# GpSimd's order at the two layers' ends, and the order of the work between the layers, in a two-layer transformer kernel

**Trace summary.** How to read it: one execution, slowest core, us unless ns; L and a number is a source line. 1 busy time by engine, 2 the same in 40 slices (tenths; PEclk the granted TensorE clock), 3 DMA queues, 4 the chain that set the end, 5 groups by cost and what they waited for, 6 DMA issues and landing times.

```text
span 173.9 us, 5014 instructions
## 1 busy us (share of the span) xinstructions
PE 156.9 (90%) x1814; PEld 128.9 (74%) x1814; DVE 116.7 (67%) x309; ACT 118.4 (68%) x236; POOL 93.9 (54%) x258
## 2 busy tenths in 40 slices
PE   7998989999999789698897889999999899889993
PEld 5576668878787577597786878878787687589893
DVE  7669778879787954366148687987988675255122
ACT  3359888789887758663688266978997677862420
POOL 8546558888627775847688253475644054451000
PEclk9999999999999999999999699999999999999999
DMA  5936634126306000045000002430330000001101
GB/s 146 294 134 181 254 99 109 29 77 176 89 16 204 0 6 0 0 124 199 0 0 2 4 0 58 124 89 22 102 104 4 0 4 0 4 0 36 34 20 52
DMA packets 10134, 12.15 MB, mean 70 GB/s; under 512 B 878, under 2 KB 9718, under 8 KB 10110
## 3 DMA queue, kind: packets, MB, share of 16 engines
q1 hardware_dynamic: 9790, 11.76, 22.9%
q10 hardware_dynamic: 320, 0.07, 0.2%
HBM read 11.01 MB, written 0.81 MB: 68 GB/s over the span
## 4 chain that ended last, share of the span: by engine, by line
PE 56%; DVE 14%; POOL 12%; issue 7%; ACT 6%; DMA 2%; SPq 1%; POOLq 0%; DVEq 0%; ACTq 0%
DVE nm L780 9%; PE S L1007 9%; PE bank L1139 8%; PE bank L1075 7%; PE S L1121 6%; PE bank L1104 4%; PE bank L1059 4%; PE bank L973 3%; PE bank L952 3%; PE bank L987 3%; DMA raw_q<-in_w_qkv 2%; PE bank L963 2%; POOL HS L404 2%; PE bank L1090 2%; ACT HS L475 2%
## 5 line engine op out<-in xcount | busy, mean ns | idle before, releaser
L780 DVE TENSOR_REDUCE nm<-S 128x8 f32<-128x1024 f32 x32 | 38.9, 1219 | 1.7 <-PE S L998 1.2
L523 ACT ACTIVATE Pr<-S 128x1024 f32<-128x1024 f32 x32 | 32.9, 1027 | 6.4 <-PE S L1007 5.7
L404 POOL TENSOR_TENSOR HS<-hf,HS 128x128 fp32r<-128x128 f32 x28 | 13.1, 466 | 39.7 <-ACT HS L475 39.6
L1007 PE MATMUL S<-Q2T,KT 32*128 32x128 f32 x256 | 21.1, 281 | 3.2 <-DVE nm L780 3.1
L1007 PEld LDWEIGHTS S<-Q2T,KT 32*128 32x128 f32 x256 | 17.0, 185 | 9.3 <-ACT Pr L523 5.9
L1139 PE MATMUL bank<-w,GE 128*128 128x144 f32 (+1 forms) x160 | 23.6, 301 | 0.2 <-DVE tmp L813 0.2
L1121 PE MATMUL S<-HTM,w 128*128 128x512 f32 x80 | 22.5, 411 | 0.0
L1139 PEld LDWEIGHTS bank<-w,GE 128*128 128x128 f32 (+1 forms) x160 | 21.7, 199 | 0.7 <-DVE tmp L813 0.4
L998 PE MATMUL S<-KT,Q1T 27*128 27x128 f32 x256 | 19.8, 283 | 0.0
L388 POOL TENSOR_TENSOR rstd<-veps,mhalf 128x1 f32<-128x1 f32 x32 | 17.7, 552 | 2.7
L963 PE MATMUL bank<-wq,HT 128*128 128x432 f32 x64 | 16.6, 380 | 1.6 <-ACT HT L481 1.6
(11 more groups left out here) (108 smaller groups left out, 329.9 us busy)
## 6 DMA issues: line engine op xcount, KB each, us to landing
MOD<-ada_scratch SPq DMA_DIRECT2D x12, 432.0 KB, 3.6
MOD<-ada_scratch SPq DMA_DIRECT2D x2, 864.0 KB, 6.5
wada<-in_w_ada SPq DMA_DIRECT2D x4, 216.0 KB, 4.3
raw<-in_w_fc SPq DMA_DIRECT2D x2, 288.0 KB
w<-in_w_fc SPq DMA_DIRECT2D x2, 288.0 KB
out_x<-X SPq DMA_DIRECT2D x8, 72.0 KB, 1.6
raw_q<-in_w_qkv SPq DMA_DIRECT2D x2, 216.0 KB
X<-in_x SPq DMA_DIRECT2D x1, 360.0 KB, 4.9
```

Of the source, the lines that this page charges most:

```text
L404: nc.gpsimd.tensor_tensor(hs[:, LO_A:LO_A + P], h[:, 0:P], hs[:, 0:P].bitcast(F32), ALU.subtract)
L523: nc.scalar.activation(Pr[:, half * HALF:(half + 1) * HALF], S2[:], ACT.Exp, scale=SCALE).then_inc(exp_done[half], 1)
L780: nc.vector.tensor_reduce(nm[:, n % 2, half * H // 2:(half + 1) * H // 2], s1_bank(b, half)[:].rearrange("p (h t) -> p h t", t=T), AX.X, A ...
L1007: last = nc.tensor.matmul(S2[:, k * BANK + g * T:k * BANK + (g + 1) * T], KT[r, n % 3, c], Q2T[r, c], start=True, stop=True)
```

**Old kernel.**

| what | value |
|---|---|
| median of 3 runs (lowest, highest) | 176.16 us (174.91, 176.57) |
| the profiled execution: its time, its span | 175.77 us, 173.9 us |
| busy share of the span: PE, ScalarE, VectorE, GpSimd | 90%, 68%, 67%, 54% |
| granted clock of TensorE, 94 to 98 us and 98 to 102 us | 0.81 and 0.77; 1.00 in every other window asked for (82 to 114, 150 to 174) |
| ScalarE's two copies of the second fc1 weight (L467, L469) | 0.73 and 0.72 us, at 87.55 and 91.29 us |
| VectorE's two instructions for its low part (L758, L761) | 0.89 and 0.87 us, at 88.31 and 92.04 us |
| GpSimd's shift (L395) at 88.37 us, while L758 ran; the same instruction at 83.37 us | 0.96 us; 0.27 us |

**Task.**

```python
# x: (8, 128, 144), 16 heads of 9 channels; two layers of this, each with its own weights
ada = silu(c) @ W_ada + b_ada
shift_msa, scale_msa, gate_msa, shift_mlp, scale_mlp, gate_mlp = split(ada, 6)
h = layernorm(x) * (1 + scale_msa) + shift_msa
q, k, v = heads(h @ W_qkv + b_qkv)
x = x + gate_msa * (softmax(q @ k.T / 3) @ v @ W_proj + b_proj)
h = layernorm(x) * (1 + scale_mlp) + shift_mlp
x = x + gate_mlp * (gelu(h @ W_fc1 + b_fc1) @ W_fc2 + b_fc2)
```

**Modification.** On GpSimd: the residual of batch 6 goes ahead of the low part of norm 13 in slot 8; the last third of the second qkv weight's split moves from slot 8 to slot 9, behind the inverse deviation of norm 14; the memset of GE's last tile moves from slot 6 to the start. Between the layers: the second fc1 weight is loaded when batch 7's K is evacuated, and split by ScalarE and VectorE before `between`'s gelus and attention preparation rather than in among them; one fc1 tile moves ahead of each qkv; T of h of batch 2 goes ahead of T of K of batch 1; the exponential's table is loaded at the end of `between`; the first half of the first maxima goes ahead of the evacuation of K. fc2 of batch 5 (GB + 1) takes bank b7 in place of b4 and goes ahead of T of Q2 of batch 0, behind the wait for the evacuation of Q.

```diff
--- before.py
+++ after.py
@@ -185,7 +185,7 @@
         x2_done = sem("x2_done")
 
         def fc2_bank(l, b):
-            return b7 if b % 2 and (l == L - 1 or b < GB) else b4
+            return b7 if b % 2 and (l == L - 1 or b < GB + 2) else b4
 
         def ht_bank(q):
             return {1: fc1_bank[3], 2: b4}.get(q, b5)
@@ -330,9 +330,10 @@
                         load_mod2(l, b - 3)
                     if b == 5 and l + 1 < L:
                         load_qkv(l + 1)
+                    if b == B - 1 and l + 1 < L:
+                        load_fc1(l + 1)
                 if l + 1 < L:
                     load_mod1(l + 1)
-                    load_fc1(l + 1)
                     load_proj(l + 1)
             for b in range(B):
                 sp.wait_ge(x2_done, B * (L - 1) + b + 1)
@@ -415,21 +416,25 @@
                     inv_std(q0 + q)
                     if q < B:
                         modulate(q0 + q, l, q)
+                if i == LAST and l + 1 < L:
+                    low_weights(l + 1, 2, raw_q, wq, 3 * C, wq_hi, wq_ready)
                 if i == LAST:
                     add_residual(n - 2, i - 2)
-                for q in norms(i):
+                for q in norms(i)[0:1]:
                     low_part(q0 + q)
-                if 0 <= i - 2 < B - 1:
+                if i == B:
                     add_residual(n - 2, i - 2)
-                if 6 <= i < 9 and l + 1 < L:
+                for q in norms(i)[1:]:
+                    low_part(q0 + q)
+                if 0 <= i - 2 < B - 2:
+                    add_residual(n - 2, i - 2)
+                if 6 <= i < 8 and l + 1 < L:
                     low_weights(l + 1, i - 6, raw_q, wq, 3 * C, wq_hi, wq_ready)
                 if l == 0 and i in FC1_PIECES:
                     if i == 1:
                         pool.wait_ge(const_in, 16)
                     part, first, end = FC1_PIECES[i]
                     low_weights(0, part, raw_1, w1[:, 0, :, :], MT * P, w1_hi, w1_ready, first, end)
-                if l == 0 and i == 6:
-                    nc.gpsimd.memset(GE[:, :, MT - 1, :], 1.0).then_inc(pool_cleared, 1)
 
             nc.gpsimd.memset(mhalf[:], -0.5).then_inc(mhalf_set, 1)
             for l in range(L):
@@ -442,6 +447,7 @@
             low_weights_first()
             inv_std(1)
             inv_std(2)
+            nc.gpsimd.memset(GE[:, :, MT - 1, :], 1.0).then_inc(pool_cleared, 1)
             low_part(2)
             slot(0, 0)
             for l in range(L):
@@ -563,8 +569,6 @@
                     exp_half(n0, 0)
                 if 0 <= i + 1 < B and k_on_scalar(i + 1):
                     evac_kt(n0 + i + 1)
-                if l > 0 and i == 0:
-                    evac_q1(n0 + 1)
                 for q in transposes(i)[0:1] if not late_transposes(i) else []:
                     if q < B:
                         evac_ht(q0 + q, n0 + q)
@@ -573,10 +577,8 @@
                 if i == LAST:
                     gelu(NG * l, 0, 0)
                     gelu(NG * l, 0, 1)
-                if 0 <= i + 1 < B and (l == 0 or i > 0):
+                if 0 <= i + 1 < B:
                     evac_q1(n0 + i + 1)
-                if l > 0 and i == 0:
-                    nc.scalar.activation(table[:], mhalf[:], ACT.Exp)
                 if i in (6, 7) and l + 1 < L:
                     if i == 6:
                         act.wait_ge(qkv_done, n0 + B)
@@ -618,19 +620,18 @@
                 q0, n0, gg = 2 * B * l, B * l, NG * l - 1
                 high_part(q0)
                 gelu(gg, 1, 0)
+                gelu(gg, 1, 1)
                 evac_ht(q0, n0)
-                gelu(gg, 1, 1)
+                gelu(gg, 1, 2)
                 split_qkv(n0)
-                gelu(gg, 1, 2)
                 high_part(q0 + 1)
+                gelu(gg, 1, 3)
                 evac_q1(n0)
-                high_weights(0, l, raw_1, w1[:, l, :, :], MT * P, raw_1_in, w1_hi)
                 evac_ht(q0 + 1, n0 + 1)
-                gelu(gg, 1, 3)
                 gelu(gg, 1, 4)
                 split_qkv(n0 + 1)
                 high_part(q0 + 2)
-                high_weights(1, l, raw_1, w1[:, l, :, :], MT * P, raw_1_in, w1_hi)
+                nc.scalar.activation(table[:], mhalf[:], ACT.Exp)
 
             nc.scalar.dma_start(cT[:, 0, :], cond_t[0:P, :]).then_inc(cond_in, 16)
             act.wait_ge(cleared, 1)
@@ -674,9 +675,13 @@
                 q0, n0 = 2 * B * l + B, B * l
                 gelu(NG * l, 0, 3)
                 gelu(NG * l, 0, 4)
+                if l + 1 < L:
+                    high_weights(0, l + 1, raw_1, w1[:, l + 1, :, :], MT * P, raw_1_in, w1_hi)
                 evac_htm(q0 + B - 2, n0 + B - 2)
                 high_part(q0 + B - 1)
                 evac_htm(q0 + B - 1, n0 + B - 1)
+                if l + 1 < L:
+                    high_weights(1, l + 1, raw_1, w1[:, l + 1, :, :], MT * P, raw_1_in, w1_hi)
                 if l + 1 < L:
                     between(l + 1)
                 else:
@@ -829,8 +834,6 @@
                 q0, n = 2 * B * l, B * l + i
                 if 0 <= i + 1 < B and not k_on_scalar(i + 1) and (l > 0 or i > 1):
                     evac_kt(n + 1)
-                if l > 0 and i == 0:
-                    neg_max(i, n, 0)
                 if l > 0 and i == 1:
                     residual2(l - 1, GB + 2)
                 if 0 <= i - 2 < B:
@@ -844,14 +847,14 @@
                     if q >= B:
                         scale_mlp(q0 + q, l, q - B)
                         shift_mlp(q0 + q, l, q - B)
-                if l > 0 and i == 0:
-                    residual2(l - 1, GB)
                 if l == 0 and i == 0:
                     neg_max(1, 1, 0)
                 if 0 <= i + 2 < B:
                     low_qk(n + 2)
                 if 0 <= i and i + 1 < B and (l > 0 or i > 0):
                     neg_max(i + 1, n + 1, 0)
+                if l > 0 and i == 0:
+                    residual2(l - 1, GB)
                 if l > 0 and i in (0, 1):
                     residual2(l - 1, GB + 2 * i + 1)
                 for q in split_norms(i)[1]:
@@ -867,15 +870,16 @@
                 n = B * l
                 residual2(l - 1, 1)
                 stats(l, 1)
+                low_weights(l, 0)
                 residual2(l - 1, 2)
                 residual2(l - 1, 3)
+                low_weights(l, 1)
                 stats(l, 2)
                 low_qk(n)
                 evac_kt(n)
-                low_weights(l, 0)
                 stats(l, 3)
                 low_qk(n + 1)
-                low_weights(l, 1)
+                neg_max(0, n, 0)
 
             nc.vector.memset(cT[:, 1, :], 0.0).then_inc(cleared, 1)
             nc.vector.memset(warm[:].bitcast(F32), 0.0).then_inc(warm_ready, 1)
@@ -979,6 +983,8 @@
                     pe.wait_ge(ot_evac, n - 2)
                 elif b > 0:
                     pe.wait_ge(q1_evac, n)
+                    if b == 2 and n > B:
+                        pe.wait_ge(mul2_done, n - 2 - B + GB + 2)
                 elif n == 0:
                     pe.wait_ge(h_ready, 2)
                 else:
@@ -1127,7 +1133,7 @@
                 if b == 0:
                     pe.wait_ge(w2_in, 32 * (l + 1))
                     pe.wait_ge(mul_done, n + B)
-                elif l < L - 1 and b > GB:
+                elif l < L - 1 and b == GB + 3:
                     pe.wait_ge(mul2_done, n)
                 elif b >= 2:
                     pe.wait_ge(mul2_done, n - 1)
@@ -1169,11 +1175,14 @@
                 if l > 0 and i == 0:
                     first_scores(n)
                     fc2(l - 1, GB, n - B + GB)
+                    pe.wait_ge(split_done, n + 2)
+                    pe.wait_ge(lo_done, n + 2)
+                    transpose_h(q0 + 2)
                 if 0 <= i + 1 < B:
                     transpose_k(l, i + 1, n + 1)
                 if l > 0 and i == 0:
                     transpose_q(1, n + 1)
-                for q in transposes(i)[0:1] if not late_transposes(i) else []:
+                for q in transposes(i)[0:1] if (l == 0 or i > 0) and not late_transposes(i) else []:
                     if 1 <= q <= B:
                         pe.wait_ge(lo_done, n - i + q)
                         if l == 0 and i == 1:
@@ -1209,10 +1218,13 @@
                     transpose_o(n - 2)
                 if 0 <= i <= B:
                     pair_y(i, n)
+                if l > 0 and i == 0:
+                    pe.wait_ge(q1_evac, n + 2)
+                    fc2(l - 1, GB + 1, n - B + GB + 1)
                 if 0 <= i < B:
                     transpose_q2(i, n)
-                if l > 0 and i in (0, 1):
-                    fc2(l - 1, GB + 2 * i + 1, n - i - B + GB + 2 * i + 1)
+                if l > 0 and i == 1:
+                    fc2(l - 1, GB + 3, n - 1 - B + GB + 3)
                 if i >= B:
                     fc1(l, 0, 1 if i == B else 3)
                 if 0 <= i - 2 < B:
@@ -1229,14 +1241,15 @@
 
                 q0, n = 2 * B * l, B * l
```

(7 more changed lines are left out.)

**Predicted.** PE was taken as busy for 90% of the span, with waits on GpSimd, VectorE and ScalarE at three places. Gains of 1.2 + 1.6 + 1.6 = 4.4 us, cut to 4.0, gave 172.2 us, range 169.8 to 174.6.

**Outcome.** Change in run time: -2.9%.

The changed kernel takes 169.81 us (median; 169.58 to 170.18), the kernel before 175.53 us beside it (174.33 to 176.57). The ratio is 0.971, with a 95% interval of 0.966 to 0.976. The profiled execution took 169.58 us with a span of 167.8 us, before 173.9. The profiled execution before is one with a fall, and there it lies in the passage between the layers.

What follows compares the result with a forecast made beforehand.

Steps and rivals of the forecast that it cites:

- The layers' ends: End of each layer: batch 6's residual ahead of norm 13's low part gives PE back about 1.2 us.
- The memset: First layer's chain, ahead of the residual: moved to the start into a GpSimd wait, half of 0.89 us saved, 0.4.
- The passage: Between the layers: earlier first maximum and fc2 of batch 5 in the wait save 2.5 us, less 0.9, leaving 1.6.
- The deduction for the forward split: Between the layers: 0.9 us taken off because VectorE's weight instructions run beside GpSimd's chain for the next layer's first batch.
- Some should be eaten by the next wait: Whole kernel: part of the summed 4.4 us is lost in the next wait, leaving 4.0 us.
- The way to a slower kernel: Layer's end: late second fc1 weight puts 3.2 us of split ahead, no gain reaches PE, 179.4 us; slower by over 1%: 0.04.

**Why the prediction was right, and where its sum was off.**

Forecast were 172.2 us, 169.8 to 174.6, and faster by over 1%; measured were 169.81 us against 175.53. The direction was right for the reason given, but the gain was put too low (4.0 us forecast, 5.7 measured), and that the time still lies in the range, by 0.01 us, is luck.

**The main cause.** GpSimd's order gives most of the gain: the residual of batch 6 and a memset no longer stand in its program ahead of work that VectorE, and behind it PE, waited for. Put alone into the kernel before, the new GpSimd order gives 170.76 and 171.01 us in its two executions at a clock of 1.00, against 174.19 for the kernel before at that clock: 3.2 to 3.4 us. By the traces it is 0.93 for the memset and the qkv split, 1.38 for the first layer's end and 1.41 for the second's, 3.72 in all; the 0.3 to 0.5 us between the two counts were not followed up. The rest is the passage between the layers: 0.6 us where the clock did not fall before (the new passage alone took 173.59 us against the same 174.19), and 2.2 us in the profiled execution, where it did.

**The layers' ends: right in mechanism, and nearly in size.** The step was that the residual of batch 6, held up behind the low part of norm 13, holds up VectorE's statistics and normalisation and so PE, which had idled 1.20 us; 1.2 us were booked for each end. With the residual alone put back, the ends lost 1.38 and 1.41 us, and the idle 1.20 us stood ahead of the same transposes again.

**The memset: booked too small.** Half of its 0.89 us was booked, 0.4; by difference the whole of it came, 0.93 us with a few hundredths for the qkv split. After it, the chain of the kernel before came back to GpSimd in every slot up to the residual of batch 6, so there was no slack to eat the other half. At the start it runs from 11.54 to 12.50 us ahead of a wait of 1.60 us that remains, and costs nothing.

**The passage: the step that failed.** The step was that the earlier first maximum and fc2 of batch 5 in the wait save 2.5 us, less 0.9 for VectorE's weight work beside GpSimd; 1.6 in all. The profiled execution gained 2.22, but not for this reason:

- fc2 of batch 5 in Q's bank ahead of T of Q2 is worth nothing. With it put back alone (and the VectorE residual that goes with it) the kernel took 169.69 us and the passage 24.60 us, 0.29 less than with the change. In the kernel before the 2.53 us looked like work in the wrong place; they were 1.3 us of work at a fallen clock.
- The clock is the larger part. With four matmuls on zeros put into a wait of the old passage, the clock stayed at 1.00 and the passage took 25.51 us in place of 27.11: 1.60 us, and the kernel before took 1.6 us longer in executions at 0.99 than in those at 1.00 on the same chip. This was counted into the price of the old order, as if each execution paid it; the clock fell in 10 of 28. With the new passage, whole or with a part undone, none of the 27 executions measured has a clock below 0.998 over the span.
- The deduction for the forward split was right in size, 0.9 us until GpSimd's h of the next layer's first batch was done. It is no net loss: with the split alone put back, h came 0.9 us earlier and the kernel still took 170.74 us, with a passage 0.55 us longer, since the split's VectorE and ScalarE work then stands ahead of the maxima.
- So of the 0.62 us at full clock (25.51 - 24.89, the first with the zeros, since the kernel before has no trace at full clock) the forward split gives 0.55 and the fc2 takes 0.29. If the parts simply add, the remaining 0.36 falls to the order of the maxima, of the transposes of h and K and of the fc1 tiles, which were not tried apart.

**"Some should be eaten by the next wait": wrong.** 0.4 us was taken off the sum of 4.4. The attention of the second layer between the passage and its end took 45.59 us before and 45.60 after, and in the six kernels of the experiments 45.58 to 45.78: gains ahead of it arrive whole, in these traces. The parts add up to 2.31 + 0.62 + 1.41 = 4.34 us. The medians at a clock of 1.00 give 4.4 to 4.8 us (174.19 to 174.62 less 169.81); the executions with a fall raise the measured gain to 5.7.

**The way to a slower kernel did not come.** It was that the second fc1 weight arrives late and its split holds up the layer's end. The weight was there: ScalarE's first copy started at 73.54 us straight after a gelu. Its 0.71 us fell into a wait for PE, and the second copy's 0.73 us into a wait for GpSimd's h, of which 1.24 us remained.

The Trainium skill, in "SBUF — State Buffer", section "Who interferes with whom", says that a VectorE instruction with two SBUF inputs contends with a GpSimd instruction that reads SBUF, and that the order of issue decides which of the two is blocked. The trace agrees as to the overlap: GpSimd's instruction took 1.15 us while VectorE's of 0.85 us ran, and 0.46 us without it. It does not show the order: GpSimd's record starts 0.04 us ahead of VectorE's (77.03 and 77.07 us), and yet GpSimd's is the one that is stretched. The Trainium skill's "TensorE: Matmul & The Clock Gate", section "What's actually happening", puts PE's clock down to how busy it has been lately. The kernel whose wait was filled with matmuls on zeros is in keeping with that, its clock at 0.998 or more in ten executions of ten; the runs do not settle it, since the kernel before kept 1.00 without them in 11 of 15 on the same chip.

**What to carry to other kernels.**

Look in the chain of waits for short instructions of an engine that is far from busy, and ask what stands behind them in program order: moving one addition of 0.49 us ahead of two small subtractions and a copy was worth 1.4 us at each of two places, for no work saved. Before a slow stretch of matmuls is priced as work to be moved, read the granted clock of that stretch, and see whether it falls in every execution. And before work is put into a wait, compare its length with that wait and look for the wait behind it: 1.4 us of fc2 in a wait of 0.60 us only moved the idle time.

**What the runs showed of the hardware.**

The granted clock fell to its lower level in a passage where PE was far from idle. In the kernel before, PE was busy 1.20 of 2 us from 92 to 94 and 1.46 of 2 us from 94 to 96, with waits of 0.80 and 0.91 us, and from 96 to 102 its clock was 0.61, 0.53 and 1.00 by stretches of 2 us. In the kernel before with GpSimd's new order alone, the same two waits came with a longer fall: 0.77 from 92 to 94 us, 0.50 from 94 to 98 and 0.52 from 98 to 100.

The kernel before kept a clock of 1.00 over the span in 18 of 28 executions, so its order of work does not decide it by itself. With the second of the two waits filled, the clock was 0.998 or more in ten executions of ten. What decides between the executions stays open, and so does which part of the new passage keeps the clock up, since with the fc2 alone or the split alone put back it stayed at 0.998 or more too, in four executions each.
